# Bias through TensorE, the outer degree scale folded into the adjacency, and the output sum on GpSimd

### What is the reference?

```python
h = relu(layernorm(x))                                   # x: 8 x 1024 x 256
deg = adj.sum(axis=1); d = where(deg > 0, rsqrt(deg), 0) # adj: 1024 x 1024
x = x + (adj * d[:, None] * d[None, :]) @ (h @ W0) + bias
h = relu(layernorm(x)) @ W1
s1, s2 = h @ a1, h @ a2
att = softmax(leaky_relu(s1[:, None] + s2[None, :], 0.2) * adj, axis=2)
x = x + elu(att @ h + beta * h)
```

### What does the change do?

- The bias less 1 is cut into a float16 high part (the first 64 partitions) and a low part (the last 64), and one more matmul with a constant matrix opens each row tile of `mix`.
- Every adjacency row is multiplied by its own `dinv` on VectorE before it is transposed; all row sums are made on ScalarE, and the inverse roots are made for two row tiles at a time. The x1 update then has one constant scale and covers 512 columns.
- The ELU sum on VectorE covers 512 columns, and `xmid + elu` is one GpSimd addition over 512 columns. The accumulating DMAs are gone, both those of the output and those of the bias.
- The instruction orders of all five engines in `run` are different, among them the second halves of the h1 and h2 transposes, which are now issued at the end of a step.

```diff
+        adj_scaled = score
-            def add_bias(bb, s, q, k):
...
-                pool.dma_start(xin[:, s % 2, rows], bias_rows[:].unsqueeze(1).broadcast_to([P, TK, C]),
-                               accum_op=ALU.add).then_inc(biased[k], 16)
             def add_out(bb, s, q, j):
                 slot = 2 * (j % 2)
-                wait_first(pool, elu_sum, NT * bb + 2 * j + 2)
-                pool.dma_start(xmid[:, s % 2, 2 * j:2 * j + 2], elu_neg[:, slot:slot + 2],
-                               accum_op=ALU.add).then_inc(out_added[j], 16)
+                wait_first(pool, elu_sum, PAIRS * bb + j + 1)
+                pool.tensor_tensor(xmid[:, s % 2, 2 * j:2 * j + 2].rearrange("p t c -> p (t c)"),
+                                   xmid[:, s % 2, 2 * j:2 * j + 2].rearrange("p t c -> p (t c)"),
+                                   elu_neg[:, slot:slot + 2].rearrange("p t c -> p (t c)"), ALU.add).then_inc(out_made, 1)
...
             def mix(bb, s, q, j):
...
                     rows = slice((2 * j + i) * P, (2 * j + i + 1) * P)
+                    pe.matmul(mix_ps[:, j % 2, i * C:(i + 1) * C], bias_sum[:], bias_parts[:], start=True, stop=False)
                     for m in range(NT):
...
-                                     (g0_hi[:, m], g0_lo[:, m]), m == 0, m == NT - 1)
+                                     (g0_hi[:, m], g0_lo[:, m]), False, m == NT - 1)
...
+            def scale_adj(n):
+
+                dve.wait_ge(dinv_made, n // CUT + 1)
+                if n >= RING:
+                    dve.wait_ge(adjT_tr, n - RING + 1)
+                dve.tensor_scalar(adj_scaled[:, n % RING], adj_rows[:, n], dinv[:, n:n + 1], None, ALU.mult).then_inc(adj_scaled_made, 1)
...
             def x1_stats_2(bb, s, q, j):
                 tiles = range(2 * j, 2 * j + 2)
                 wait(dve, out_stored[s % 2][j], (q + s // 2) * 16)
-                dve.wait_ge(biased[j // 2], 16 * (bb + 1))
                 dve.wait_ge(mix_done, PAIRS * bb + j + 1)
-                for i, t in enumerate(tiles):
-                    dve.scalar_tensor_tensor(xmid[:, s % 2, t], mix_ps[:, j % 2, i * C:(i + 1) * C], dinv_out[:, t:t + 1],
-                                             xin[:, s % 2, t], ALU.mult, ALU.add).then_inc(x1_made, 1)
+                dve.scalar_tensor_tensor(xmid[:, s % 2, 2 * j:2 * j + 2].rearrange("p t c -> p (t c)"), mix_ps[:, j % 2],
+                                         1.0 / (ADJ_SCALE * W_SCALE), xin[:, s % 2, 2 * j:2 * j + 2].rearrange("p t c -> p (t c)"),
+                                         ALU.mult, ALU.add).then_inc(x1_made, 1)
...
             def elu_sums(bb, s, q, j):
                 slot = 2 * (j % 2)
-                for i in range(2):
-                    dve.wait_ge(elu_relu, NT * bb + 2 * j + i + 1)
-                    dve.scalar_tensor_tensor(elu_neg[:, slot + i], elu_neg[:, slot + i], 1.0, elu_pos[:, i],
-                                             ALU.min, ALU.add).then_inc(elu_sum, 1)
+                part = elu_neg[:, slot:slot + 2].rearrange("p t c -> p (t c)")
+                dve.wait_ge(elu_relu, NT * bb + 2 * j + 2)
+                dve.scalar_tensor_tensor(part, part, 1.0, elu_pos[:].rearrange("p t c -> p (t c)"),
+                                         ALU.min, ALU.add).then_inc(elu_sum, 1)
...

             def run(b, s, q):
-                if live(s):
-                    turn_h2_lo(b, s, q, 1)
-                if 1 <= s + 1 < B:
-                    turn_h1(b + 1, s + 1, q, 1)
...
                 if live(s + 1):
                     turn_h2_hi(b + 1, s + 1, q, 1)
+                    turn_h2_lo(b + 1, s + 1, q, 1)
+                if 1 <= s + 2 < B:
+                    turn_h1(b + 2, s + 2, q, 1)
```

More of the change, by code:

```diff
@@ L70, in two_layers @@
         beta_ident = sb("beta_ident", [P, P], F32)
-        bias_rows = sb("bias_rows", [P, C], F32)
+        bias_parts = sb("bias_parts", [P, C], F16)
+        bias_sum = sb("bias_sum", [P, P], F16)
         w0_hi = sb("w0_hi", [P, CT, C], F16)
@@ L82, in two_layers @@
         dinv = sb("dinv", [P, NT], F32)
-        dinv_out = sb("dinv_out", [P, NT], F32)
+        deg_some = sb("deg_some", [P, NT], F32)
+        dinv_raw = sb("dinv_raw", [P, NT], F32)
         st1 = sb("st1", [P, NT, 6], F32)
@@ L101, in two_layers @@
         inv_sum = sb("inv_sum", [P, 2, NT], F32)
[L103 to L106, removed]
+        raw = pT_hi[:].rearrange("p r j i -> p (r j i)").bitcast(F32)
+        w0_raw = raw[:, 0:CT * C].rearrange("p (k c) -> p k c", k=CT)
+        w1_raw = raw[:, CT * C:2 * CT * C].rearrange("p (k c) -> p k c", k=CT)
+        a_rows = raw[:, 2 * CT * C:3 * CT * C].rearrange("p (i c) -> p i c", i=2)
+        bias_rows = s2_rows[:, 0:C]
+        bias_less = s2_rows[:, C:2 * C]
+        deg_junk = pT_lo[:].rearrange("p r j i -> p r (j i)")
+        adj_scaled = score
         hw_ps = ctx.enter_context(nc.psum_tensor("hw_ps", [P, 2, HALF], F32))
@@ L118, in two_layers @@
         x_loaded = [sem(f"x_loaded_{parity}") for parity in range(2)]
-        out_added = [sem(f"out_added_{j}") for j in range(PAIRS)]
         out_stored = [[sem(f"out_stored_{parity}_{j}") for j in range(PAIRS)] for parity in range(2)]
-        consts, bias_ready, passed = map(sem, ("consts", "bias_ready", "passed"))
+        consts, bias_less_made, bias_hi_made, bias_ready, passed = map(
+            sem, ("consts", "bias_less_made", "bias_hi_made", "bias_ready", "passed"))
         wa_dot, wa_scaled, w_hi_made, wa_hi_made, w_split = map(sem, ("wa_dot", "wa_scaled", "w_hi_made", "wa_hi_made", "w_split"))
-        deg_even, deg_odd, dinv_made = map(sem, ("deg_even", "deg_odd", "dinv_made"))
+        deg_made, deg_step, dinv_made, adj_scaled_made = map(sem, ("deg_made", "deg_step", "dinv_made", "adj_scaled_made"))
         adjT_tr, adjT_hi_made, adjT_lo_made = map(sem, ("adjT_tr", "adjT_hi_made", "adjT_lo_made"))
@@ L126, in two_layers @@
             sem, ("bn1", "stats1", "ve1_made", "rs1_made", "sc1_made", "mr1_made", "norm1", "h1_made", "h1_hi_made", "h1_split"))
-        biased = [sem(f"biased_{k}") for k in range(NK)]
         h1T_hi_landed = [sem(f"h1T_hi_landed_{k}") for k in range(NK)]
@@ L248, in run @@
                     store(b - 1, s - 1, q, 1)
+                    store(b - 1, s - 1, q, 2)
                 if live(s):
                     turn_p(b, s, q, 0)
-                if live(s - 1):
-                    store(b - 1, s - 1, q, 2)
+                if 1 <= s + 2 < B:
+                    turn_h1(b + 2, s + 2, q, 0)
                 if live(s):
@@ L382, in _, with inverse_root @@
-            pool.wait_ge(dinv_made, 4)
+            def inverse_root(cut):
+                t = slice(cut * CUT, (cut + 1) * CUT)
+                pool.wait_ge(deg_made, CUT * (cut + 1))
+                pool.tensor_scalar(deg_pos[:, t], deg[:, t], 0.0, None, ALU.is_gt).then_inc(deg_step, 1)
+                pool.tensor_scalar(deg_some[:, t], deg[:, t], 1.2e-38, None, ALU.max).then_inc(deg_step, 1)
+                pool.wait_ge(deg_step, 3 * cut + 2)
+                pool.tensor_tensor(dinv_raw[:, t], deg_some[:, t], neg_half[:, t], ALU.pow).then_inc(deg_step, 1)
+                pool.wait_ge(deg_step, 3 * cut + 3)
+                pool.tensor_tensor(dinv[:, t], dinv_raw[:, t], deg_pos[:, t], ALU.mult).then_inc(dinv_made, 1)
@@ L383, in _ @@
+            for cut in range(ADJ_CUTS):
+                inverse_root(cut)
+            pool.wait_ge(dinv_made, ADJ_CUTS)
             for k in range(NK):
                 norm_1(0, 0, 0, k)
[L385 to L388, removed]
@@ L389, in _ @@
-            for k in range(NK):
-                add_bias(0, 0, 0, k)
             iterations(pool, run)
@@ L397, in _, with degree, hi_adjT @@
             act.dma_start(a_rows, a.rearrange("(i c) o -> o i c", i=2).broadcast_to([P, 2, C])).then_inc(small_loaded, 16)
-            act.dma_start(bias_rows[:], bias.rearrange("(o c) -> o c", o=1).broadcast_to([P, C])).then_inc(small_loaded, 16)
+            act.dma_start(bias_rows, bias.rearrange("(o c) -> o c", o=1).broadcast_to([P, C])).then_inc(small_loaded, 16)
             act.dma_start(beta_col[:], beta.rearrange("(o c) -> o c", o=1).broadcast_to([P, 1])).then_inc(small_loaded, 16)
[L401 to L411, removed]
+            def degree(n):
+                act.wait_ge(adj_loaded[n // CUT], 16)
+                act.activation(deg_junk[:, n % RING], adj_rows[:, n], ACT.Copy,
+                               accum_out=deg[:, n:n + 1]).then_inc(deg_made, 1)
+            def hi_adjT(n):
+                act.wait_ge(adjT_tr, n + 1)
+                act.activation(adjT_hi[:, :, n * P:(n + 1) * P], tr_ps[:, n % 2].rearrange("p (m i) -> p m i", m=NT),
+                               ACT.Copy, scale=ADJ_SCALE).then_inc(adjT_hi_made, 1)
+            degree(0)
+            degree(1)
+            degree(2)
+            degree(3)
+            act.wait_ge(deg_made, 1)
+            degree(4)
+            act.wait_ge(deg_made, 2)
```

(121 more changed lines are left out.)

149 lines of the change are left out of this document (44 added, 105 removed).

### What does the profiler show before the change?

The page is one execution under the profiler, slowest core; times in us unless marked ns, Lnnn a source line. Parts: engine busy times, 40 slices in busy tenths (PEclk is TensorE's granted clock), DMA queues, the critical chain, the costliest instruction groups (busy, mean ns, idle before and its releaser), DMA issues.

```text
span 549.2 us, 11473 instructions
## 1 busy us (share of the span) xinstructions
PE 455.7 (83%) x3968; PEld 392.5 (71%) x3968; DVE 441.4 (80%) x956; ACT 407.2 (74%) x667; POOL 208.9 (38%) x235
## 2 busy tenths in 40 slices
PE   1508958988899889985899989988999899976672
PEld 1407846877788778874788778877888798864552
DVE  3843334998999899987699899889999899889970
ACT  2751453788978898787688898878878996889861
POOL 2141462347234642563253723453256323520010
PEclk9958997999999999999899999999999999998898
DMA  8664464599899999999499989999998999879995
GB/s 288 237 84 70 59 159 53 92 164 207 151 173 197 213 171 174 173 230 156 81 183 201 207 154 173 198 215 169 162 181 157 155 186 152 143 135 184 162 145 143
DMA packets 234953, 89.77 MB, mean 163 GB/s; under 512 B 204432, under 2 KB 229648, under 8 KB 234896
## 3 DMA queue, kind: packets, MB, share of 16 engines
q1 hardware_dynamic: 220864, 71.33, 68.0%
q0 software_dynamic: 13056, 16.78, 20.1%
q10 hardware_dynamic: 976, 0.92, 0.6%
HBM read 13.50 MB, written 8.39 MB: 40 GB/s over the span
## 4 chain that ended last, share of the span: by engine, by line
PE 31%; DVE 27%; DMA 13%; SPq 8%; ACT 8%; issue 8%; POOL 5%; POOLq 0%; DVEq 0%; ACTq 0%
PE mix_ps L596 7%; PE mix_ps L597 6%; PE mix_ps L598 6%; DVE score L819 5%; DVE elu_neg L843 4%; DMA h1T_lo<-h_lo 4%; DVE score L804 3%; DMA out_x<-xmid 3%; SPq L236 3%; DVE score L824 3%; DMA adj_rows<-in_adj 3%; PE tr_ps L668 3%; PE tr_ps L672 3%; PE tr_ps L669 3%; SPq L234 2%
## 5 line engine op out<-in xcount | busy, mean ns | idle before, releaser
L596 PE MATMUL mix_ps<-g_hi,adjT_hi 128*128 128x256 f16 x512 | 139.6, 273 | 0.8 <-DVE g_lo L753 0.8
L597 PE MATMUL mix_ps<-g_lo,adjT_hi 128*128 128x256 f16 x512 | 139.6, 273 | 0.0
L598 PE MATMUL mix_ps<-g_hi,adjT_lo 128*128 128x256 f16 x512 | 139.6, 273 | 0.0
L668 PE MATMUL tr_ps<-g_hi,pT_hi 128*128 128x256 f16 x512 | 117.9, 276 | 11.9 <-DMA pT_hi<-p_hi 11.8
L669 PE MATMUL tr_ps<-g_lo,pT_hi 128*128 128x256 f16 x512 | 117.9, 276 | 0.0
L482 ACT ACTIVATE p_hi<-score 128x1024 f16<-128x1024 f32 x64 | 67.7, 1058 | 38.3 <-DVE score L832 38.2
L819 DVE SCALAR_TENSOR_TENSOR score<-tr_ps,s_col,score 128x1024 f32<-128x1024 f32 x64 | 81.4, 1271 | 0.3 <-ACT score L467 0.3
L824 DVE CUSTOM_DVE_ANT_0 score<-score,adj_rows 128x1024 f32<-128x1024 f32 x64 | 79.2, 1238 | 0.9 <-DVE score L819 0.7
L472 ACT ACTIVATE score<-score,neg_max 128x1024 f32<-128x1024 f32 x64 | 73.3, 1145 | 7.1 <-DVE neg_max L827 7.1
L804 DVE TENSOR_TENSOR score<-score,p_hi 128x1024 f16<-128x1024 f32 x64 | 77.6, 1212 | 0.6 <-ACT p_hi L482 0.6
L338 POOL DMA_DIRECT2D xmid<-elu_neg x32 | 28.9, 904 | 128.5 <-DVE elu_neg L843 128.5
(11 more groups left out here) (78 smaller groups left out, 888.8 us busy)
## 6 DMA issues: line engine op xcount, KB each, us to landing
xin<-in_x SPq DMA_DIRECT2D x8, 1024.0 KB, 6.1
xin<-bias_rows POOLq DMA_DIRECT2D x16, 512.0 KB, 7.6
xmid<-elu_neg POOLq DMA_DIRECT2D x32, 256.0 KB, 4.1
out_x<-xmid SPq DMA_DIRECT2D x32, 256.0 KB, 3.6
adj_rows<-in_adj SPq DMA_DIRECT2D x4, 1024.0 KB, 15.6
pT_hi<-p_hi SPq DMA_TRANSPOSE x64, 3.6
pT_lo<-score SPq DMA_TRANSPOSE x64, 3.5
score<-in_L_gnn_weight ACTq DMA_DIRECT2D x1, 256.0 KB, 5.2
```

The lines of the kernel that those rows point to most:

```text
L596: pe.matmul(dst, left[0], right[0], start=first, stop=False)
L597: pe.matmul(dst, left[0], right[1], start=False, stop=False)
L598: return pe.matmul(dst, left[1], right[0], start=False, stop=last)
L668: pe.matmul(dst, pT_hi[:, r, m], g1_hi[:, s % 2, m], start=m == 0, stop=False)
```

### What were the times without the change?

| | |
|---|---|
| median of three runs | 551.29 us (550.42 to 563.08) |
| the profiled execution | 551.12 us, span 549.2 us |
| TensorE matmul busy | 455.7 us (83%), 3968 instructions |
| VectorE busy | 441.4 us (80%), 956 |
| ScalarE busy | 407.2 us (74%), 667 |
| GpSimd busy | 208.9 us (38%), 235 |
| chain that ended last | TensorE 31%, VectorE 27%, DMA 13%, SyncE's queue 8%, ScalarE 8%, issue 8%, GpSimd 5% |
| DMA queue of GpSimd (accumulating) | 16.78 MB, 20.1% of 16 engines' span |
| DMA queue of SyncE | 71.33 MB, 68.0% of 16 engines' span |

### What happened to the run time?

New time over old: 0.9604, so faster.

| | before | after |
|---|---|---|
| median of ten runs each | 555.42 us (550.42 to 563.08) | 531.31 us (528.62 to 536.12) |
| profiled execution | 551.12 us, span 549.2 us | 530.69 us, span 528.9 us |

The ratio is 0.9604, with a 95% interval of 0.9562 to 0.9647: the kernel is 4% faster.

What follows compares the result with a forecast made beforehand. TensorE and VectorE were taken to share the limit, with TensorE staying. 1.6 us x 7 batches = 11 us, some 3 of the stall, 4 at the end, 1 back: 17 us, so 534 us, range 519 to 549.

Steps and rivals of the forecast that it cites:

- In the loop it returns buffers and DMA time earlier: Output addition in the batch loop: replacing the accumulating DMA frees buffers and DMA time sooner; no size given.
- TensorE as the floor: Steady batches: eight bias matmuls add 0.9 us, raising TensorE's floor to 54.7 us per batch; at most about 2 us winnable.
- VectorE saves 26 us, 3.3 per batch, and falls to 49 us per batch: ELU sum and x1 update over 512 columns: 42.0 + 28.0 us become 43.5 us, so VectorE stops being a co-limit.
- 690 ns for the ELU sum: VectorE's ELU sum before: 690 ns, twice per pair of tiles; one operation over 512 columns should cost about 680 ns.
- GpSimd's addition 1.1 us: Output addition on GpSimd: about half of the 2150 ns of 1024 columns, against 4.1 us for the DMA to land.
- The end 4 us: Kernel end: the output addition is once on the path, so replacing its DMA saves 3 to 4 us with its issue.
- the start +1 us: Kernel start: row sums and scaling now precede the adjacency transposes while bias work leaves; costs 1 us.
- The stall of 8 us: Stretch between the two full ones: only 411 matmuls and transposes advance, losing about 8 us; some 3 us should return.
- The strongest way to the other side: All five engines' rewritten orders: a similar stall in every second batch eats the gain, about 552 us or above; no separate chance.

### Why the prediction came out as it did

Forecast was 534 us (519 to 549), 17 us less than the kernel before; that went from 555.4 to 531.3 us in the medians of ten, and the two traces differ by 20.3 us. The direction and the size came out, several terms and the reason did not.

**The main cause of the gain is that the output is added by GpSimd and no longer by an accumulating DMA, together with orders that use it.** With that addition alone put back to a DMA the changed kernel took 558.1 us, 26.8 us more; the same swap in the old orders cost 16.9 us (545.2 to 562.1). The new orders bring 14 us once the addition is on GpSimd (545.2 to 531.3), 4 us without it (562.1 to 558.1, with intervals that overlap), and on the kernel before alone they cost 23 us (577.0). Of the 26.8 us, 8 to 12 go through ScalarE, which waits for its ELU slots: with a third pair of slots they came back. The rest was not fully divided. Moving a store out of SyncE's way gave 2 us by the ratios, within the uncertainty, and left VectorE waiting 11.2 us for stores that free `xmid`. In the old orders, h1T_lo transposes with such a DMA in flight landed after 4.8 us in the mean (3.1 to 6.9), and after 3.4 without one.

What the bias on TensorE, the folded scale and the wider operations bring was measured only together: with the output still added by DMA they cost 8 us in the old orders (554.2 to 562.1) and bring 19 us in the new ones (577.0 to 558.1). How much of this is the bias DMAs that left is not shown. Nor is it shown what GpSimd's addition would bring in the kernel before: the 17 and 27 us hold for kernels that have the other mechanisms.

- **"In the loop it returns buffers and DMA time earlier", said of the removed output DMA: named, not priced.** This is the step that failed. The prediction's sum has 4 us for that DMA at the end of the kernel and nothing for it in the loop, unless in the 3 us of the stall, where putting it back cost 17 to 27 us. The chain of the kernel before held no such DMA itself, but what stands behind it and beside it: 19.0 us of stores, 22.0 us of h1T_lo transposes and 8% of SyncE's queue. After, the stores are 2.9 us, those transposes are gone from it and the queue is 1%.
- **TensorE as the floor: held where it is full.** Forecast was 54.7 us per batch; the full stretch gives 54.1. Against 56.3 to 57.2 before, that is 2 to 3 us per batch, forecast was 1.6. But other stretches are not full, and there TensorE sets nothing: without the 64 bias matmuls, 7 us of work, the kernel took 538.3 us and not 524.
- **VectorE saves 26 us, 3.3 per batch, and falls to 49 us per batch: failed.** The two operations saved 23.6 us (70.0 to 46.4), but its whole busy time fell by 5.2 us, 0.65 per batch. In the stretches of 165 to 221 and 277 to 333 us it is busy 53.2 and 53.7 of 56 us, more than the 52.1 and 52.2 then. Two things were missed: scaling the adjacency (5.8 us, at the start), and operations of 1024 columns that grew from 1212 and 1238 to 1316 and 1315 ns, 11.6 us in all. In the old orders with the new mechanisms they are 1214 and 1240 ns, so it is the orders that put them beside GpSimd's long operations.
- **690 ns for the ELU sum was read as the price of two short operations: mis-read.** Its median was 417 ns. 15 of the 64 ran beside a GpSimd subtraction and took 1587 ns in the mean; 48 ran beside none and took 415. Widening saves about 0.15 us per pair (2 x 0.42 to 0.69); the rest of the saving comes from the orders. The new orders alone, with the short sums, had them at 421 ns in the mean; the old orders with the wide sum had it at 1116 ns, not 680.
- **GpSimd's addition 1.1 us: 1.28 us in the median, 1.57 in the mean.** The Trainium skill, in GPSIMD Engine Reference, section Engine selection, has such two-input operations about twice as slow as on VectorE; the trace agrees in its 1.26 us at the end, where both engines are free, against 0.69 us of VectorE's over as many columns.
- **The end 4 us, the start +1 us:** the piece from the last ELU sum to the end gave 2.2 us, the attention of the last batch before it gave 4.2 more, which was not forecast, and the start gave 1.1 us instead of costing 1.
- **The stall of 8 us, of which 3 were to come back:** the interval of 64.7 us is 58.6 now, 6.1 us back; the next one, 56.6 before, is 59.5. There is still a loss of 4 to 5 us in two batches.
- **The strongest way to the other side, that the new orders bring stalls of their own:** they do, with the old mechanisms (577.0 us), and don't in the kernel as changed.

The seven intervals between batches gave 12.8 us where 14 were forecast. The forecast took them from a relieved VectorE that would let TensorE fill up. VectorE was hardly relieved, and with the output DMA kept the same changes end at 558.1 us. So the total was hit by luck, for a reason that the forecast did not price.

### What carries over to other kernels?

Price an accumulating DMA in the middle of a pipeline by what waits behind its landing (the slot that it reads, the store after it, the queue that issues the store) and by the transfers beside it. Here 32 additions of 1.3 us in the median, on an engine with idle time, were worth 17 to 27 us in place of DMAs that landed after 4.1 to 4.5 us. Try the operation and the order together: here the new operations alone brought 1%, and the new orders alone cost 4%. And when the mean of a group lies far above its median, look for what runs beside the long ones before pricing a wider operation.

### What did the hardware show beside this?

A VectorE operation with two inputs in SBUF that meets one of GpSimd's subtractions does not share the time with it; in every case counted below, a VectorE operation that started second stood until the subtraction was done. The timeline of the changed kernel (start, us, engine, line):

```profile
356.93 2.13 POOL L333 TENSOR_TENSOR h_lo<-h_f,h_hi 128x1024 f16<-128x1024 f32 x1
...
357.56 2.58 DVE L849 CUSTOM_DVE_ANT_0 score<-score,adj_rows 128x1024 f32<-128x1024 f32 x1
```

The subtraction ends at 359.06, and the VectorE operation at 360.14, 1.08 us later, about its usual 1.21 us. All seven executions of L849 that started after a subtraction ended 1.08 us after its end. Sorted by what GpSimd ran beside them, the executions of L849 in the changed kernel are 39 beside nothing at 1212 ns, 6 beside this subtraction at 2182 ns in the mean, 12 beside the small operation on 4 columns (`ve`) at 1205 ns. The leaky-ReLU operation L844, which reads one input from PSUM, took 1277 ns beside the subtraction (18 times) and 1275 beside nothing (16 times). So in this trace only operations with both tensors in SBUF pay beside a subtraction. The timeline of the kernel before has the same at the ELU sums:

```profile
344.39 2.69 DVE L843 SCALAR_TENSOR_TENSOR elu_neg<-elu_neg,elu_pos 128x256 f32<-128x256 f32 x2
...
344.54 2.26 POOL L321 TENSOR_TENSOR h_lo<-h_f,h_hi 128x1024 f16<-128x1024 f32 x1
```

Two sums of 0.42 us took 2.69 us together. The first had started 0.15 us before the subtraction and took its usual time, the second stood for it. So it was with all 15 sums that met a subtraction: four started before it and took 0.42 us, eleven started after it and ended 0.28 us after its end.
